# Attention and mixture of experts on one core: guard rows and a last tile loaded from its end in place of 32 fills, and another order of late shared tiles and row scatters

## The chip, the cores and the metric

The kernel runs on one core of one Trainium2 chip. The metric is the device time of one execution in microseconds; lower is better. The engines are named as in the profile: PE (TensorE), DVE (VectorE), ACT (ScalarE), POOL (GpSimd) and SP (SyncE, which here only issues DMAs).

## What is computed

For 16 sequences of 128 tokens with 256 channels, all float32, the reference computes cross attention (32 query heads, 8 key/value heads of width 8, keys and values from a context) and then a mixture of experts. Cut to what matters here:

```python
x = x + xattn(layernorm(x), ctx, ctx)
h = layernorm(x).reshape(2048, 256)
w, idx = top_k(softmax(h @ wr.T), 6)          # 32 experts, 6 a token
w = w / (w.sum(-1) + 1e-20)
# expert e takes its first C = 2*2048*6/32 = 768 tokens
ye = (silu(xe @ wg[e]) * (xe @ wu[e])) @ wd[e] # inner width 176
y = sum over a token's 6 experts of w * ye
sh = (silu(h @ sg) * (h @ su)) @ sd            # shared expert, inner width 352
x = x + y + sh
```

## The kernel before, in words

The program has three stages. All order is written out by hand: each engine has one program, and semaphores tie them together.

**Attention steps.** `steps` runs `step(b, h, u)` for b from -3 to 17. Step b holds the attention of sequence b, the preparation of later ones (`has(b, 2)`, `has(b, 3)`: layer norm and query and key parts of b + 2, statistics of b + 3) and the end of earlier ones (`has(b, -1)`: residual, second layer norm, router logits of sequence b - 1; `has(b, -2)`: top-6 choice, positions and scatter of chunk b - 2). A chunk is the 128 tokens of a sequence. `u` is b's parity and picks buffers. Inside a step PE, ACT and DVE count `kv` from 0 to 7. For chunk c, DVE makes `mk` (which experts, L1141), PE adds counts up in "pos" (L870, L871), DVE turns them into `pp` (L1187) and `slot` (L1195), the row for each of the 6 choices, and POOL copies the token number into the row buffer (L412) and issues six indirect DMAs (L416) that write the 128 rows of `rowbuf` to DRAM, in `slot_rows`. Each expert has a region of 17 blocks of 128 rows there.

The shared expert of chunks 0 to 9 is computed inside the steps. Chunks 10 to 15 ("late", `EARLY = 10`) keep their normed rows in DRAM (`n2T_d`, stored by SP at L308), and SP loads them back with `load_xs` (L271) once the last attention product (`pv`) is done, since the place in SBUF is that of the attention weights. For late chunk s, `late_gu(s)` is 24 matmuls on PE (L732), `late_tanh` two activations (L523, L528), `late_h` four DVE operations (L995 to L1005, in the buffers `pr_or_xT_sg` and `hs_or_y` in turn), `late_down(s)` six matmuls (L741) and `late_y(s)` one activation (L546); `store(s)` writes the result (SP, L329). Before the change the first, `late_gu(10)`, stands behind step 16 on PE, and `late_gu(11)` in step 17 behind `count_all` (L718), the sum over all tokens of each expert's count.

**Tables.** DVE turns the counts into a table of 128 tiles (`tables`, L1026 to L1079): for each tile its expert `etab`, the block of rows it loads `btab`, and `gone`, which sends the rows past an expert's count out of bounds. A tile that no expert needs reads a block of zeros of its own (`IDLE_BLOCK`, written once by SP at L282). Only an expert's first rows are written by the scatters, so the last tile of an expert would read rows that nobody wrote: SP writes 128 rows behind each expert's count. Each of these 32 fills reads its start from the table `ftab`:

```python
row_at = nc.values_load(ftab[0:1, e:e + 1], ...)      # L333
sp.dma_start(xe_d...[bass.ds(row_at, P), 0:XCOLS],
             rb[:, 1, 0:XCOLS]).then_inc(fill_st, 16)  # L335
```

They stand on SP behind the copy of the last token numbers (`id_ready`, L350), eight to a group with a late store between the groups, and the loads of the first expert tiles wait for all of them (L359) and for all scatters (`pair_st`).

**Expert tiles.** 128 tiles. SP loads tile i's rows (`load_rows`, L344 and L346), PE transposes them (L696), DVE copies them (L977), PE multiplies by the expert's gate and up weights (L709), ACT and DVE gate (L553, L1018), PE transposes and multiplies down (L777, L786, L788), ACT scales (L660), and POOL adds the rows to the output by indirect DMA (L487). SP runs three to four tiles ahead.

Of the kernel before, what the change touches and what calls it, by code (L numbers as in the profile page):

```python
# [27 lines left out]
I32 = mybir.dt.int32  # L28
# [26 lines left out]
IDLE_BLOCK = NEXP * REG_BLOCKS  # L55
ALL_BLOCKS = IDLE_BLOCK + 1
# [11 lines left out]
def build(nc, x, ctx, wrT, wgu, wdn0, wdn1, wsgu, wsd, out):  # L68
    xe_d = nc.dram_tensor("slot_rows", (ALL_BLOCKS, P, XROW), F32, kind="Internal").ap()
# [4 lines left out]
    with es:  # L74
# [21 lines left out]
        jcol = sb("jcol", [P, 1])  # L96
        thr = sb("thr", [P, CAP_BLOCKS])
# [64 lines left out]
        btab = qsf[0:1, MOE_TILES:2 * MOE_TILES].bitcast(I32)  # L162
        gone = qsf[:, 2 * MOE_TILES:3 * MOE_TILES].bitcast(U32)
        ftab = qsf[0:1, 3 * MOE_TILES:3 * MOE_TILES + NEXP].bitcast(I32)
# [3 lines left out]
        blk = sb("blk", [P, 1])  # L168
        blc = sb("blc", [P, 1])
# [5 lines left out]
        idle = sb("idle", [P, 1])  # L175
# [19 lines left out]
        blk_ready idle_ready blc_ready fill_ready idle_st one_ready onc_ready cce_ready nv_ready nvb_ready h_pad et_mm et_ready  # L195
# [12 lines left out]
        fill_st = sem("fill_st")  # L208
# [54 lines left out]
        def _(sp):  # L263
# [18 lines left out]
            sp.dma_start(xe_d[IDLE_BLOCK, :, :], rb[:, 0, :]).then_inc(sig["idle_st"], 16)  # L282
# [4 lines left out]
            def step(b, h, u):  # L287
# [7 lines left out]
                if has(b, 0):  # L295
# [35 lines left out]
            def fill(e):  # L331

                row_at = nc.values_load(ftab[0:1, e:e + 1], engines=(mybir.EngineType.SP,), min_val=0,  # L333
                                        max_val=NEXP * REGION - P, skip_runtime_bounds_check_because="a region's start and a count of tokens")
                sp.dma_start(xe_d.rearrange("b p c -> (b p) c")[bass.ds(row_at, P), 0:XCOLS],  # L335
                             rb[:, 1, 0:XCOLS]).then_inc(fill_st, 16)

            def load_rows(i, r):

                if not isinstance(i, int) or i >= 4:  # L340
# [3 lines left out]
                block_at = nc.values_load(btab[0:1, bass.ds(i, 1)], engines=(mybir.EngineType.SP,), min_val=0,  # L344
                                          max_val=IDLE_BLOCK, skip_runtime_bounds_check_because="a minimum with the last block")
# [944 lines left out]
```

## Time and profile before

| | us |
|---|---|
| median of 3 runs | 675.82 |
| lowest and highest | 671.22, 680.66 |
| the profiled execution | 673.6 |
| its span in the profile | 671.8 |
| mean granted TensorE clock | 0.958 of full |
| attention steps, late shared tiles and tables | about 0 to 303 |
| expert tiles | about 308 to 654 |
| last additions | about 654 to 672 |

The profile is of one execution. Times in its rows count from the start of the span, "SPq" is SP's own queue, "PEld" a weight load. PEclk is the clock that TensorE was granted: 1.00 is 2.4 GHz and 0.50 is 1.2 GHz.

### The profile page before, as it was taken

What the parts mean: (1) busy time and instruction counts of PE and PEld (TensorE: products, weight loads), DVE (VectorE), ACT (ScalarE), POOL (GpSimd) and SP (SyncE); (2) the same over time, 40 slices, a digit from 0 to 9 for tenths busy, and PEclk for the clock granted to TensorE, in tenths of its full rate; (3) what the DMA queues carried; (4) which work ended last, traced back from release to release, by engine and by line L of the source; (5) the groups of instructions that cost most, each with busy time, mean ns of one, the idle gap of its engine ahead of it and who ended that gap; (6) DMA issues with size and microseconds to landing.
All of it is one profiled execution on the core that took longest, in us unless ns stands there. A gap on an engine that the chain in (4) does not pass through costs nothing.

```text
span 671.8 us, 15483 instructions
## 1 busy us (share of the span) xinstructions
PE 600.1 (89%) x3719; PEld 404.8 (60%) x3720; DVE 319.2 (48%) x1149; ACT 334.9 (50%) x770; POOL 370.1 (55%) x489
## 2 busy tenths in 40 slices
PE   3889999999999885856999999999999999999980
PEld 2436666566664424854767777777777777777750
DVE  4657777777777753621233333333333333333320
ACT  4678777877878862112433433433433433433430
POOL 6224666666667757300556556556556556556562
PEclk9989999999998887887999999999999999999995
DMA  3334555666555565553566565666566556563206
GB/s 116 100 109 145 185 183 198 193 211 202 180 180 182 196 217 200 175 179 112 98 102 103 94 103 97 102 97 106 94 99 105 94 95 105 97 104 76 54 11 125
DMA packets 68603, 87.75 MB, mean 131 GB/s; under 512 B 14944, under 2 KB 58848, under 8 KB 68320
## 3 DMA queue, kind: packets, MB, share of 16 engines
q1 hardware_dynamic: 45216, 56.97, 27.8%
q0 software_dynamic: 23360, 30.46, 25.3%
q8 instruction: 12, 0.20, 0.1%
q14 instruction: 15, 0.12, 0.1%
HBM read 47.81 MB, written 45.84 MB: 139 GB/s over the span
## 4 chain that ended last, share of the span: by engine, by line
PE 77%; DVE 4%; ACT 4%; issue 4%; SPq 4%; POOL 2%; DMA 2%; DVEq 0%; POOLq 0%; ACTq 0%
PE ps L709 26%; PE ps L786 8%; PE ps L788 8%; PE ps L937 5%; PE ps L732 5%; PE ps L777 4%; PE ps L696 4%; PE ps L858 3%; PE ps L818 3%; PE ps L741 2%; PE ps L688 2%; PE ps L853 2%; SPq L335 2%; PE ps L825 2%; SPq L333 2%
## 5 line engine op out<-in xcount | busy, mean ns | idle before, releaser
L709 PE MATMUL ps<-wgu_s,pr_or_xT_sg 128*128 x512 | 185.2, 484 | 0.2 <-DVE pr_or_xT_sg L977 0.2
L487 POOL DMA_INDIRECT out<-qT_or_xg_yy,ixa x64 | 99.6, 1556 | 108.9 <-ACT qT_or_xg_yy L660 58.3
L1018 DVE TENSOR_TENSOR at_n2T_or_h<-pr_or_xT_sg,ps 128x176 f32<-128x176 f32 x128 | 43.3, 338 | 206.5 <-ACT pr_or_xT_sg L553 206.5
L487 POOL DMA_INDIRECT acc<-qT_or_xg_yy,ixa x64 | 99.8, 1559 | 65.7 <-ACT qT_or_xg_yy L660 46.8
L416 POOL DMA_INDIRECT slot_rows<-rowbuf,slot x96 | 94.6, 985 | 37.9 <-issue 25.4
L709 PEld LDWEIGHTS ps<-wgu_s,pr_or_xT_sg 128*128 128x128 f32 x512 | 87.1, 189 | 44.8 <-issue 2.9
L660 ACT ACTIVATE qT_or_xg_yy<-ps,wj 128x256 f32<-128x256 f32 x128 | 60.7, 474 | 100.8 <-PE ps L788 90.0
L1101 DVE TENSOR_REDUCE nm<-ps 128x4 f32<-128x512 f32 x128 | 87.5, 686 | 33.5 <-PE ps L818 29.3
L572 ACT ACTIVATE pr_or_xT_sg<-ps 128x512 f32<-128x512 f32 x128 | 75.0, 598 | 36.5 <-PE ps L858 35.4
L553 ACT ACTIVATE pr_or_xT_sg<-ps 128x176 f32<-128x176 f32 x128 | 40.7, 318 | 101.7 <-PE ps L709 101.6
L786 PE MATMUL ps<-wdn_s,n_rem_or_hT 128*128 x256 | 76.6, 381 | 0.6 <-ACT n_rem_or_hT L668 0.6
L788 PE MATMUL ps<-wdn_s,n_rem_or_hT 128*128 x256 | 76.1, 379 | 0.0
L696 PEld LDWEIGHTS ps<-idf,qT_or_xg_yy 128*128 128x128 f32 x256 | 36.1, 142 | 46.3 <-issue 32.7
L696 PE MATMUL ps<-idf,qT_or_xg_yy 128*128 128x128 f32 x256 | 49.1, 274 | 12.8 <-DMA qT_or_xg_yy<-slot_rows 12.8
L977 DVE COPY pr_or_xT_sg<-ps 128x256 f32<-128x256 f32 x128 | 53.7, 419 | 14.0 <-PE ps L696 13.8
L818 PE MATMUL ps<-kT,qT_or_xg_yy 64*128 64x128 bf16 x512 | 49.9, 232 | 5.5 <-DVE nm L1101 4.5
L788 PEld LDWEIGHTS ps<-wdn_s,n_rem_or_hT 128*128 128x128 f32 x256 | 48.6, 190 | 6.6
L853 PE MATMUL ps<-qT_or_xg_yy,kT 64*128 64x512 bf16 x128 | 48.6, 401 | 3.2 <-ACT pr_or_xT_sg L572 2.9
L777 PE MATMUL ps<-idf,at_n2T_or_h 128*128 128x128 f32 x256 | 49.0, 273 | 0.9 <-DVE at_n2T_or_h L1018 0.9
L668 ACT ACTIVATE n_rem_or_hT<-ps 128x256 f32<-128x256 f32 x128 | 48.3, 377 | 0.9 <-PE ps L777 0.9
L858 PE MATMUL ps<-mT,kvsel 64*128 64x512 bf16 x128 | 48.5, 399 | 0.0
L937 PE MATMUL ps<-pr_or_xT_sg,vx 128*32 128x512 f32 x256 | 38.2, 673 | 7.3 <-ACT pr_or_xT_sg L572 7.3
(157 smaller groups left out, 839.2 us busy)
## 6 DMA issues: line engine op xcount, KB each, us to landing
qT_or_xg_yy<-slot_rows SPq DMA_DIRECT2D x128, 146.0 KB, 2.4
wgu_s<-wgu SPq DMA_DIRECT2D x16, 704.0 KB
wdn_s<-wdn SPq DMA_DIRECT2D x32, 256.0 KB
slot_rows<-rowbuf SPq DMA_DIRECT2D x32, 146.0 KB, 1.8
xq<-x SPq DMA_DIRECT2D x16, 128.0 KB, 4.2
xr<-x SPq DMA_DIRECT2D x16, 128.0 KB, 2.3
out<-x SPq DMA_DIRECT2D x16, 128.0 KB, 2.0
n_transposed<-at_n2T_or_h SPq DMA_DIRECT2D x16, 128.0 KB
```

What stands on the lines that cost most here:

```text
L416: g.indirect_dma_start(xe_d.rearrange("b p c -> (b p) c"), bass.IndirectOffsetOnAxis(ap=slot[:, u, k:k + 1], axis=0), rb[:, u, :], None).t ...
L487: g.indirect_dma_start(acc_d[r % 2], bass.IndirectOffsetOnAxis(ap=ixa[:, r:r + 1], axis=0), yy[:, r % 4, :], None, bounds_check=T - 1, oob ...
L572: a.activation(pr[:, kv, :], ps[:, SE + kv % 2, :], ACT.Exp, scale=SCALE).then_inc(sig["expd"], 1)
L696: last = t.transpose(ps[:, XB, c * P:(c + 1) * P], xg[:, r % 4, c * P:(c + 1) * P], idf[:, :])
L709: last = t.matmul(ps[:, GB + w, 0:GU], x[:, c * P:(c + 1) * P], wgu_s[:, bass.ds(e, 1), c, :].rearrange("p a f -> p (a f)"), start=(c == 0 ...
L777: last = t.transpose(ps[:, HB + w, c * P:(c + 1) * P], hh[:, w, c * P:(c + 1) * P], idf[:, :])
L786: t.matmul(ps[:, YB + w, 0:D], hT[:, w, 0:P], wdn0_s[:, bass.ds(e, 1), :].rearrange("p a f -> p (a f)"), start=True, stop=False)
L788: t.matmul(ps[:, YB + w, 0:D], hT[:, w, P:2 * P], wdn1_s[:, bass.ds(e, 1), :].rearrange("p a f -> p (a f)"), start=False, stop=True).then_ ...
L818: last = t.matmul(ps[:, SM + kv % 2, g * S:(g + 1) * S], qT[rows, o, kv // 2, g * S:(g + 1) * S], kT[rows, o, kv // 2, :], start=True, sto ...
L858: t.matmul(ps[:, SE + kv % 2, :], kvsel[rows, kv, :], mT[rows, :], start=False, stop=True).then_inc(sig["s2"], 1)
L937: last = t.matmul(ps[VPAD * j:VPAD * (j + 1), OB, :], vx[:, u, kv, :], pr[:, kv, :], start=True, stop=True)
L1101: v.tensor_reduce(nm[:, :, kv], ps[:, SM + kv % 2, :].rearrange("p (g t) -> p g t", g=G), X, ALU.max, negate=True).then_inc(sig["rowmax"], 1)
```

## The change

Five things, in the order of the program:

1. Each expert's region now opens with 128 guard rows (`GUARD`). Counting starts behind them: `run` starts at block `17 e + 1` and not `17 e`. In the steps, behind the loads of the weights of experts 2b and 2b + 1, SP writes ones to the guard rows of these two, in three DMAs with pieces of 512, 512 and 256 bytes. That is 48 DMAs of 256 pieces each.
2. The 32 fills, their table `ftab`, the wait for the last token numbers and the zero block with its one DMA are gone.
3. Tile jr of an expert with n rows is loaded from row `region + min(128 (jr + 1), n)`, so the last tile ends at the last row written and its first rows repeat those of the tile before, or are guard rows. `gone` now drops a tile's first rows (`back` counts down) and not its last. A tile that no expert needs loads the last rows of expert 31 and drops all of them.
4. POOL issues the six scatters of a chunk as three before and three behind the statistics work of `has(b, 3)`.
5. `late_gu(10)` moves on PE from the end of step 16 to its `kv == 0`, `late_gu(11)` from step 17 to the end of step 16; `late_tanh` and `late_h` move with them. SP issues the first four loads of expert tiles ahead of the stores of chunks 14 and 15, where only that of 15 stood behind them.

```diff
+GUARD = P
-    xe_d = nc.dram_tensor("slot_rows", (ALL_BLOCKS, P, XROW), F32, kind="Internal").ap()
+    xe_d = nc.dram_tensor("slot_rows", (NEXP, REGION, XROW), F32, kind="Internal").ap()
...
-            sp.dma_start(xe_d[IDLE_BLOCK, :, :], rb[:, 0, :]).then_inc(sig["idle_st"], 16)
...
                     sp.dma_start(wdn1_s[:, bass.ds(e, 2), :], wdn1[:, bass.ds(e, 2), :]).then_inc(sig["w_in"], 16)
+                    eo = xe_d[bass.ds(e, 2), 0:GUARD, :].rearrange("e p c -> p e c")
+                    sp.dma_start(eo[:, :, 0:P], ones[:, :].unsqueeze(1).broadcast_to([P, 2, P])).then_inc(sig["guard_st"], 16)
+                    sp.dma_start(eo[:, :, P:2 * P], ones[:, :].unsqueeze(1).broadcast_to([P, 2, P])).then_inc(sig["guard_st"], 16)
+                    sp.dma_start(eo[:, :, 2 * P:XROW], ones[:, 0:XROW - 2 * P].unsqueeze(1).broadcast_to(
+                        [P, 2, XROW - 2 * P])).then_inc(sig["guard_st"], 16)
...
-            sp.wait_ge(sig["fill_ready"], 1)
-            sp.wait_ge(sig["id_ready"], B)
-            for k in range(4):
-                for e in range(8 * k, 8 * k + 8):
-                    fill(e)
-                store(EARLY + k)
-            store(EARLY + 4)
+            for s in range(EARLY, B - 2):
+                store(s)
             sp.wait_ge(sig["et_ready"], 3)
             for i in range(2):
                 sp.wait_ge(pair_st[i], 16 * TOPK * (B // 2))
-            sp.wait_ge(fill_st, 16 * NEXP)
-            sp.wait_ge(sig["idle_st"], 16)
+            sp.wait_ge(sig["guard_st"], 16 * 3 * (NEXP // 2))
             for i in range(4):
                 load_rows(i, i)
+            store(B - 2)
             store(B - 1)
...
+                if has(b, -2):
+                    scatter(b - 2, u, (0, 1, 2))
                 if has(b, 3):
                     pool.wait_ge(sig["mean1"], b + 4)
...
-                    scatter(b - 2, u)
+                    scatter(b - 2, u, (3, 4, 5))
...
+                    if kv == 0 and isinstance(b, int) and b == B:
+                        late_gu(EARLY)
...
                 if isinstance(b, int) and b == B:
-                    late_gu(EARLY)
+                    late_gu(EARLY + 1)
                 if isinstance(b, int) and b == B + 1:
                     count_all()
-                    late_gu(EARLY + 1)
                     late_down(EARLY)
...
-                    v.tensor_copy(ftab, ps[0:1, LB, 0:NEXP]).then_inc(sig["fill_ready"], 1)
...
+                    v.tensor_tensor(last[:, :], upto[:, :], cce[:, :], ALU.min).then_inc(sig["last_ready"], 1)
+                    dve.wait_ge(sig["last_ready"], 1)
+                    v.scalar_tensor_tensor(row[:, :], ej[:, :], float(REGION), last[:, :], ALU.mult,
+                                           ALU.add).then_inc(sig["row_ready"], 1)
```

On PE, from the last transposes of attention outputs in step 16 to the matmul of `count_all`, stood before (the lines of L732 are `late_gu(10)` and `late_gu(11)`, L870 and L871 are the positions of chunks 14 and 15, L888 and L900 the transposes and logits of chunk 15):

```order
L825 MATMUL ps<-idf,OT 128x128 x4
L870 MATMUL ps<-mk,before 128x32
L871 MATMUL ps<-run,ones 128x32
L888 MATMUL ps<-idf,rowbuf 128x128 x2
L900 MATMUL ps<-wr_s,at_n2T_or_h 128x32 x2
L732 MATMUL ps<-pr_or_xT_sg,wsgu_s 128x128 x8
L732 MATMUL ps<-pr_or_xT_sg,wsgu_s 96x128 x4
L870 MATMUL ps<-mk,before 128x32
L871 MATMUL ps<-run,ones 128x32
L718 MATMUL ps<-run,ones 128x32
L732 MATMUL ps<-pr_or_xT_sg,wsgu_s 128x128 x8
L732 MATMUL ps<-pr_or_xT_sg,wsgu_s 96x128 x4
```

Now the same stretch reads (L733 is the old L732, L873 and L874 the old L870 and L871, L891 the old L888, L903 the old L900, L719 the old L718):

```order
L826 MATMUL ps<-idf,OT 128x128 x4
L733 MATMUL ps<-pr_or_xT_sg,wsgu_s 128x128 x8
L733 MATMUL ps<-pr_or_xT_sg,wsgu_s 96x128 x4
L873 MATMUL ps<-mk,before 128x32
L874 MATMUL ps<-run,ones 128x32
L891 MATMUL ps<-idf,rowbuf 128x128 x2
L903 MATMUL ps<-wr_s,at_n2T_or_h 128x32 x2
L733 MATMUL ps<-pr_or_xT_sg,wsgu_s 128x128 x8
L733 MATMUL ps<-pr_or_xT_sg,wsgu_s 96x128 x4
L873 MATMUL ps<-mk,before 128x32
L874 MATMUL ps<-run,ones 128x32
L719 MATMUL ps<-run,ones 128x32
```

`late_gu(10)` went ahead of the positions of chunk 14, and `late_gu(11)` ahead of those of chunk 15 and of `count_all`.

On SP, behind the last weights, stood before:

```order
L299 DMA wdn_s<-wdn 128x512
L308 DMA n_transposed<-at_n2T_or_h 128x256
L271 DMA pr_or_xT_sg<-n_transposed 128x256 x5
L292 DMA out<-x 128x256
L308 DMA n_transposed<-at_n2T_or_h 128x256
L271 DMA pr_or_xT_sg<-n_transposed 128x256
L333 TENSOR_LOAD qs
L335 ISA
L335 DMA slot_rows<-rowbuf 128x292
L333 TENSOR_LOAD qs
```

Now, from behind the weights on, it reads (L298 to L300 are the guard rows, L310 the old L308, L269 the old L271, L331 the late stores, L339 and L342 the first tile's load):

```order
L298 DMA slot_rows<-ones 128x2x128
L299 DMA slot_rows<-ones 128x2x128
L300 DMA slot_rows<-ones 128x2x64
L310 DMA n_transposed<-at_n2T_or_h 128x256
L269 DMA pr_or_xT_sg<-n_transposed 128x256 x5
L289 DMA out<-x 128x256
L310 DMA n_transposed<-at_n2T_or_h 128x256
L269 DMA pr_or_xT_sg<-n_transposed 128x256
L331 DMA acc<-qT_or_xg_yy 128x256 x4
L339 TENSOR_LOAD qs
L342 ISA
L342 DMA qT_or_xg_yy<-slot_rows 128x292
```

The fills are gone, and three DMAs now stand between the weights and the store of the normed rows.

## Rows read from the trace of the kernel before

**Rows 1.** The page: busy time, share of the span and instructions of each engine.
```profile
PE 600.1 (89%) x3719; PEld 404.8 (60%) x3720; DVE 319.2 (48%) x1149; ACT 334.9 (50%) x770; POOL 370.1 (55%) x489
```
**Rows 2.** Chain that ended last, 273 to 308 us: start, us, what.
```profile
273.28 0.19 POOL rowbuf L412
...
303.01 1.78 DMA slot_rows<-rowbuf
...
305.39 2.17 DMA qT_or_xg_yy<-slot_rows
...
307.69 0.66 PE ps L696 x2
```
**Rows 3.** Timeline of PE, late tiles: start, us, engine line operation [idle before].
```profile
281.51 1.46 PE L741 MATMUL ps<-wsd_s,pr_or_xT_sg 128*128 128x256 f32 x6
...
286.77 2.82 PE L732 MATMUL ps<-pr_or_xT_sg,wsgu_s 128*128 128x128 f32 x24
...
293.38 1.46 PE L741 MATMUL ps<-wsd_s,hs_or_y 128*128 128x256 f32 x6
...
308.14 2.77 PE L741 MATMUL ps<-wsd_s,pr_or_xT_sg 128*128 128x256 f32 x6
...
313.39 0.44 PE L777 MATMUL ps<-idf,at_n2T_or_h 128*128 128x128 f32 x2 [0.91 <-DVE at_n2T_or_h L1018]
```
**Rows 4.** Timeline of DVE and ACT, same stretch.
```profile
272.73 0.35 DVE L1195 TENSOR_REDUCE slot<-pp 128x6 uint32<-128x192 f32 x1
...
278.27 0.28 DVE L1005 TENSOR_TENSOR pr_or_xT_sg<-pr_or_xT_sg,ps 96x128 f32<-96x128 f32 x1
...
290.93 0.39 ACT L546 ACTIVATE qT_or_xg_yy<-ps 128x256 f32<-128x256 f32 x1 [1.03 <-PE ps L741]
```
**Rows 5.** Timeline of PE in steps 16 and 17.
```profile
262.20 0.69 PE L888 MATMUL ps<-idf,rowbuf 128*128 128x128 f32 x2 [5.15 <-ACT rowbuf L596]
...
264.24 5.47 PE L732 MATMUL ps<-pr_or_xT_sg,wsgu_s 128*128 128x128 f32 x24
271.67 0.41 PE L870 MATMUL ps<-mk,before 128*128 128x32 f32 x2 [1.96 <-DVE mk L1141]
```
**Rows 6.** Timeline of SP: issue of the loads of the late rows.
```profile
255.37 2.31 SPq L271 DMA_DIRECT2D pr_or_xT_sg<-n_transposed  x5
```
**Rows 7.** Source line 271: time from issue to landing of its six loads.
```profile
DMA to landing us min/median/max: 2.1/3.0/3.8
```
**Rows 8.** Waits of SP's queue, 250 to 272 us: total, times, longest.
```profile
SPq L314 <- DMA n_transposed<-at_n2T_or_h: 2.2, 1, 2.2
...
SPq L271 <- PE ps L937: 0.9, 1, 0.9
```
**Rows 9.** The page's DMA queue of SP: packets, MB, share of 16 engines.
```profile
q1 hardware_dynamic: 45216, 56.97, 27.8%
```
**Rows 10.** Stretches: us, busy PE PEld DVE ACT POOL, PEclk, DMA share, GB/s.
```profile
168.00:169.00 1.00, 1.00 (x9) 0.85 (x8) 0.00 (x0) 1.00 (x3) 0.34 (x2) 1.00 0.00 0
...
274.00:275.00 1.00, 1.00 (x6) 1.00 (x6) 0.90 (x5) 0.00 (x0) 0.72 (x1) 0.50 0.00 0
```
**Rows 11.** Chain, 257 to 262 us: the last scatter of chunk 13 to its landing.
```profile
257.29 4.18 DMA slot_rows<-rowbuf,slot
```
**Rows 12.** Timeline of POOL and of ACT in one step of the loop.
```profile
165.75 0.23 POOL L462 COPY vx<-cb 128x64 f32<-128x64 f32 x1
...
169.17 1.10 POOL L416 DMA_INDIRECT slot_rows<-rowbuf,slot  x1 [0.84 <-POOL rowbuf L412]
...
175.64 0.96 POOL L416 DMA_INDIRECT slot_rows<-rowbuf,slot  x1 [0.30 <-issue]
177.86 0.23 POOL L423 TENSOR_SCALAR ve<-mv 128x1 f32<-128x1 f32 x1 [1.26 <-DVE mv L1174]
...
175.00 0.59 ACT L583 ACTIVATE n_rem_or_hT<-xq,nb,rs 128x256 f32<-128x256 f32 x1
```
**Rows 13.** Timeline of SP: the weight loads of the next step.
```profile
177.57 0.37 SPq L297 DMA_DIRECT2D wgu_s<-wgu  x1
```

More of the change, by code:

```diff
@@ L96, in build @@
         jcol = sb("jcol", [P, 1])
+        back = sb("back", [P, 1])
         thr = sb("thr", [P, CAP_BLOCKS])
@@ L329, in store @@
                 sp.dma_start(acc_d[1][s * P:(s + 1) * P, :], yy[:, q, :]).then_inc(ys_st[q], 16)
[L331 to L336, printed above, removed]
             def load_rows(i, r):
@@ L343, in load_rows @@
                     sp.wait_ge(sig["ixa_ready"], i - 3)
-                block_at = nc.values_load(btab[0:1, bass.ds(i, 1)], engines=(mybir.EngineType.SP,), min_val=0,
-                                          max_val=IDLE_BLOCK, skip_runtime_bounds_check_because="a minimum with the last block")
-                sp.dma_start(xg[:, r % 4, :], xe_d[bass.ds(block_at, 1), :, 0:XCOLS].rearrange("a p c -> p (a c)")
+                row_at = nc.values_load(rtab[0:1, bass.ds(i, 1)], engines=(mybir.EngineType.SP,), min_val=0,
+                                        max_val=(NEXP - 1) * REGION + CAP,
+                                        skip_runtime_bounds_check_because="a region's start and a minimum with its size")
+                sp.dma_start(xg[:, r % 4, :], xe_d.rearrange("e p c -> (e p) c")[bass.ds(row_at, P), 0:XCOLS]
                              ).then_inc(g_in[r % 4], 16)
-            sp.wait_ge(sig["fill_ready"], 1)
-            sp.wait_ge(sig["id_ready"], B)
-            for k in range(4):
-                for e in range(8 * k, 8 * k + 8):
-                    fill(e)
-                store(EARLY + k)
-            store(EARLY + 4)
+            for s in range(EARLY, B - 2):
+                store(s)
             sp.wait_ge(sig["et_ready"], 3)
@@ L404, in selector, with scatter @@
                                 pattern=[[2, KV // 2], [KPAD, 2], [0, P]], channel_multiplier=-1).then_inc(cs, 1)
-            def scatter(c, u):
+            def scatter(c, u, ks):
+                if ks[0] > 0:
+                    for k in ks:
+                        g.indirect_dma_start(xe_d.rearrange("e p c -> (e p) c"),
+                                             bass.IndirectOffsetOnAxis(ap=slot[:, u, k:k + 1], axis=0),
+                                             rb[:, u, :], None).then_inc(pair_st[u], 16)
+                    return
                 pool.wait_ge(sig["slot_ready"], c + 1)
@@ L414, in scatter @@
                 settle(pool)
-                for k in range(TOPK):
-                    g.indirect_dma_start(xe_d.rearrange("b p c -> (b p) c"),
+                for k in ks:
+                    g.indirect_dma_start(xe_d.rearrange("e p c -> (e p) c"),
                                          bass.IndirectOffsetOnAxis(ap=slot[:, u, k:k + 1], axis=0),
@@ L1183, in step @@
                     v.tensor_tensor(rem[:, :, :], n1[:, :, :], qs[:, :, 0:DH], ALU.subtract).then_inc(sig["qrem"], 1)
+                if isinstance(b, int) and b == B + 1:
+                    late_h(EARLY)
                 if has(b, -2):
@@ L1239, in step @@
                     v.max_index(tix[:, :], top[:, :], pe_[:, :]).then_inc(sig["tix_ready"], 1)
-                if isinstance(b, int) and b == B:
-                    late_h(EARLY)
                 if isinstance(b, int) and b == B + 1:
```

42 lines of the change are left out of this document (17 added, 25 removed).

## The prediction

> **What bounds the kernel now.** I read the page first. PE is busy for 600.1 of 671.8 us [rows 1], so the missing 72 us are worth looking for, and the chain of waits says where a part lies. From 273.28 us, where the last token numbers are copied, it leaves PE and runs through SP: 32 times a value load and a DMA issue, to the last fill, issued at 303.01 and landed 1.78 later. Then SP issues the first tile's load at 305.39, it lands 2.17 later, and PE begins the tiles at 307.69 [rows 2]. The timeline of PE beside it shows what these 30 us hide: six late shared tiles, of which the one of chunk 14 ends at 293.38 + 1.46 = 294.84 [rows 3]. From there PE has nothing to do for 12.85 us. Behind 307.69 PE sets the pace up to the end of the tiles, and nothing in the diff changes how much work a tile is. So every us by which the first tile starts earlier is a us of the span. The same holds for the attention steps ahead: there PE bounds, and the new DMAs and the new order on POOL cost only if they pass their slack.
>
> **The fills.** Removed are 32 value loads and 32 DMAs, and with them the wait from 303.01 on. What is late next is PE itself, at 294.84, or SP's new gate. That gate has three parts. First the store of chunk 13, behind ACT's copy for it, which ends at 290.93 + 0.39 = 291.32 [rows 4], and 0.46 for the issue (five DMAs took SP 2.31 [rows 6]). Then a table load and the issue, 0.60 (from the landing at 304.79 to 305.39), and the landing, 2.17 [rows 2]. That makes 291.32 + 0.46 + 0.60 + 2.17 = 294.55, a hair ahead of PE's 294.84. So with the fills alone the tiles start at 294.84: 12.85 us gained. The third part, the scatters' landing, is looked at below.
>
> **The late tiles' order.** Before, `late_gu(10)` takes 5.47 us at 264.24, PE then waits 1.96 for DVE's `mk`, and the positions of chunk 15 start at 271.67 [rows 5]. From `slot` of chunk 15, ended at 273.08, DVE goes through the tables and `late_h(11)` to 278.55 [rows 4]. PE does `late_gu(11)`, `late_down(10)`, `late_gu(12)` meanwhile and starts `late_down(11)` at 281.51 [rows 3]. Now PE is past both `late_gu` when it comes to the positions, so DVE becomes the bound there. I follow the new order from its start.
> - The rows that `late_gu(10)` needs are issued at 255.37 [rows 6] and land 3.0 later (2.1 to 3.8) [rows 7], at 258.4. The guard rows push this back: SP waited 2.2 us for the normed rows of chunk 14 to land and then another 0.9 for PE [rows 8], so they have 0.9 us to spare. The three guard DMAs stand ahead of that store, with 3 x 256 = 768 packets. The queue's packets took 0.278 x 16 x 671.8 / 45216 = 0.066 us each at 1260 bytes [rows 9]: 768 of them on 16 engines are 3.2 us at this price each, or 1.1 us at this price per byte (0.33 MB). I take 2.0, between them, as small packets cost less than these but not in proportion. Beyond the spare 0.9 that is 1.1 us of delay (0.2 to 2.3). Start: 259.5.
> - It takes 2.82 us at the high clock [rows 3] or 5.47 at the low one [rows 5]. Here PE waits for some 2.5 us ahead of it, and in this trace PE's clock was still at 1.2 GHz at 274 us, with PE busy, after a wait of 1.96 [rows 5, 10]. So a dip is likely inside it; I take the middle, 4.1: 263.6.
> - The positions of chunk 14, which this now holds up, take 0.6 (0.65 for the same two at 271.67, to DVE's start at 272.34), DVE's product 0.4, and from the transposes to the end of the logits it is 264.24 - 262.20 = 2.0 [rows 5]: `late_gu(11)` starts at 266.6, 2.4 later than `late_gu(10)` did, and at 4.1 ends at 270.7.
> - The positions of chunk 15 and DVE's two operations are 273.08 - 271.67 = 1.4 [rows 4, 5]: `slot` at 272.1. DVE's `mk` and `late_h(10)` fit under `late_gu(11)`.
> - Tables and `late_h(11)`: 278.55 - 273.08 = 5.5, less 0.2 for the table of fills that is gone: 277.4. `late_down(11)` starts there and not at 281.51: 4.1 us earlier.
> With both `late_gu` at the high clock and the guard rows at 0.2 this is 4.1 + 2.6 + 0.9 = 7.6 earlier; with both at the low clock and 2.3 it is 4.1 - 2.7 - 1.2 = 0.2 earlier. I keep 0.2 to 7.6 as the bounds.
>
> The rest of the late tiles follows PE unchanged, so PE is free at 294.84 - 4.1 = 290.7, and SP's gate at 294.55 - 4.1 = 290.5. The scatters: `slot` of chunk 14 comes at about 265, its six scatters take some 7.5 us and 1 to start, the six of chunk 15 the same, so the last is issued at about 281 and lands at most 4.18 later [rows 11], at 285.3, two us ahead of the store of chunk 13. First tile at 290.7 and not 307.69: **17.0 us** (13.1 to 20.5).
>
> **The clock at the start of the tiles.** After the long wait PE ran at 1.2 GHz: `late_down(15)` took 2.77 us there against 1.46 for the same six matmuls before, and the first tile's `h` is transposed at 313.39, 5.70 us after 307.69 [rows 3]. With no wait ahead I count 1.46 for the one and 0.3 for the tile's first transposes: 5.70 - (2.77 - 1.46) - 0.3 = 4.1. **1.6 us** more (0 to 1.8).
>
> **Scatters in two halves, and the guard rows in the steps.** In the loop POOL's copy `vx` ends at 165.98 and the first scatter now follows from about 167.0: it is the wait of 0.84 plus the token copy in front of it that stays. Three scatters of 1.27 us each (169.17 to 175.64 is five of them, 6.47) end at 171.0, and the scale and bias behind them take some 1.4: 172.4, where ACT wants them at 175.00. The other three end at 176.3 to 176.9, and POOL's next work waited until 177.86 for DVE [rows 12]. Both edits hide under PE; without that cover a late scale and bias would cost ACT, and then PE, each us it is late, 14 times. SP's three more issues per step take its idle time behind the weights. The DMA engines are idle at 168 to 169 us [rows 10] and the next weights are issued at 177.57 [rows 13], so 1.1 to 3.2 us more of queue ends long before. I cost both at 0, with 0 to 1 us for the short steps 12 and 13. DVE's new table operations are as many as the old, each within 0.1 us: 0.
>
> A rule of the Trainium skill speaks against the guard rows. The page "DMA: Bandwidth & Descriptors", Specifications, says that a transfer piece should have at least 512 B, since below it the DMA engine reads, modifies and writes. The third guard DMA has pieces of 256 bytes. If that doubled their price, 256 x 0.066 / 16 = 1.1 us more would stand ahead of the normed rows of chunk 14, and the forecast would be 1 us later. No row of this trace shows such small stores.
>
> **Sum.** 17.0 + 1.6 = 18.6 us off the profiled execution's 673.6: 655.0. The median of the runs is 675.82, 2.2 above the profiled one, so on that scale it is 657.2; I say 656, between the two. The bounds are 13.1 + 0 and 20.5 + 1.8: 660.5 and 651.3, which with the runs' own spread of some 5 us to each side is 650 to 664.
>
> **Rivals.**
> - *The order gains nothing.* `late_gu(10)` waits for rows that cannot be there earlier, its dip and the guard rows eat what PE's idle time gave, and only the fills' 12.85 and the clock's 1.6 stay: 673.6 - 14.5 = 659, and 660 on the runs' scale. For it: the low bound above is 0.2. Against it: PE idles 5.15 and 1.96 us in this stretch [rows 5], and some of it should be used.
> - *The steps get slower by a little.* The half scatters delay the scale and bias past ACT's need where steps are short, or SP's queue delays a load; 0.5 us in each of 14 steps is 7 us: 663. Against it is the slack of 2.6 us [rows 12].
> - *Slower than before.* The place is SP's queue: if a guard packet costs so much that the queue isn't empty when the next weights are issued, each step waits for the one before. The queue has from 168 to 177.57, 9 us [rows 10, 13]; that is reached at 9 x 16 / 768 = 0.19 us a packet, three times the 0.066 of [rows 9]. At 0.24 us it is 2.5 us over, in 14 steps 35: 656 + 35 = 691. What speaks for it is only that no row shows such packets in this number.
> - *Another gate holds the tiles.* The fills go, but the scatters of chunk 15, pushed back by the late positions of chunk 14, land at 290 and not 285; with 0.6 and 2.17 the first tile is at 293: 658. The change then doesn't bring what it says in full.
>
> **Chances.** Forecast 0.70, order gains nothing 0.14, steps slower by a little 0.08, slower 0.04, another gate 0.04. A measurement of this kernel tells about 2% from no change, here 13.5 us: below 662.3 is faster. The forecast and another gate fall there nearly whole, the first rival for two thirds: faster 0.83, within 2% 0.13, slower 0.04. The range of 650 to 664 takes in all but the slower case and the ends of the others.
>
> **What would show it.** Right: no value loads of fills; the first tile's transposes near 291, PE waiting under 1 us ahead of them; `late_down(15)` at 1.5 us; the tiles at the same period; a loop step as long as before. Each step can fail by itself: a wait of PE for the late rows over 4 us, `slot` of chunk 15 later than 273, ACT waiting for POOL's `nb` in the steps. The prediction is wrong if the steps grow, or if the tiles start later than 295.

## The result and the profile after

Side by side on one chip, four runs each, the changed kernel has a median of 656.11 us (655.33 to 656.74) and the kernel before 677.9 us (671.22 to 680.66): ratio 0.969, 95% interval 0.961 to 0.977. The profiled execution of the changed kernel took 656.7 us with a span of 654.9, against 673.6 and 671.8. Two executions of the experiments below were in a slower state, one of the kernel before in the second group (871.94 us at a granted clock of 0.655) and one of `before_late_new` (681.12 us); the ratios leave them out and the medians do not, so that the second group's 676.98 for the kernel before would be 675.12 without it.

The page of the changed kernel, engines and queues:

```profile
PE 594.7 (91%) x3719; PEld 401.6 (61%) x3720; DVE 317.8 (49%) x1148; ACT 334.4 (51%) x770; POOL 371.8 (57%) x490
...
q1 hardware_dynamic: 53520, 57.27, 29.5%
...
PE 83%; ACT 4%; DVE 3%; DMA 3%; issue 2%; POOL 2%; SPq 0%; POOLq 0%; DVEq 0%; ACTq 0%
```

PE does the same 3719 matmuls [rows 1]. The queue of SP has some 8300 packets more but only 0.3 MB more, which are the guard rows for the fills [rows 9]. The last line is the chain that ended last: SP's own queue has a share of 0% in it (4% before), and that is the fills gone.

Chain of waits of the changed kernel, where the chain of before ran through SP [rows 2]:

```profile
289.26 0.39 ACT qT_or_xg_yy L546
...
289.67 0.33 SPq L331
...
290.19 0.71 SPq L339
...
291.06 2.21 DMA qT_or_xg_yy<-slot_rows
...
293.41 0.41 PE ps L697 x2
```

From ACT's copy for the store of chunk 13 the first tile's rows take one store, one table load and one landing. The same place in PE's timeline, with `late_down(14)` and `late_down(15)` (L742):

```profile
291.72 1.46 PE L742 MATMUL ps<-wsd_s,hs_or_y 128*128 128x256 f32 x6
293.41 0.41 PE L697 MATMUL ps<-idf,qT_or_xg_yy 128*128 128x128 f32 x2 [0.23 <-DMA qT_or_xg_yy<-slot_rows]
293.65 1.46 PE L742 MATMUL ps<-wsd_s,pr_or_xT_sg 128*128 128x256 f32 x6
...
297.59 0.44 PE L778 MATMUL ps<-idf,at_n2T_or_h 128*128 128x128 f32 x2 [1.07 <-DVE at_n2T_or_h L1020]
```

PE waits 0.23 us ahead of the tiles where it waited 12.84, `late_down(15)` is back at 1.46 us from 2.77, and the first `h` comes 4.18 us after the first transposes where it took 5.70 [rows 3].

To see where the 16.9 us of span come from, I cut the execution at three instructions. The first is the last attention product, `pv` of sequence 15. Its row, of the changed kernel and then of before:

```profile
258.49 1.07 PE L939 MATMUL ps<-pr_or_xT_sg,vx 128*32 128x512 f32 x8 [0.69 <-ACT pr_or_xT_sg L572]
```
```profile
254.25 1.06 PE L937 MATMUL ps<-pr_or_xT_sg,vx 128*32 128x512 f32 x8 [0.69 <-ACT pr_or_xT_sg L572]
```

| stretch | before, us | after, us | difference |
|---|---|---|---|
| start to the last `pv` | 254.25 | 258.49 | +4.24 |
| `pv` to the first tile's transposes | 53.44 | 34.92 | -18.52 |
| from there to the first `h` | 5.70 | 4.18 | -1.52 |
| tiles and last additions | 358.4 | 357.3 | -1.1 |
| sum | 671.8 | 654.9 | -16.9 |

The attention steps, which the forecast put at nothing, gave 4.2 us away. The rest gave more than was forecast. Both are followed below: first the late stretch, then the steps.

### The profile page after: what moved, and what is told of

Read it like the earlier page. It is cut to its first block, busy times and chain, and to the rows that moved or that the text cites. A ratio compares the mean times of both kernels' runs of the same rounds, so it can differ in the third digit from the quotient of the medians.

```text
span 654.9 us, 15461 instructions
## 1 busy us (share of the span) xinstructions
PE 594.7 (91%) x3719; PEld 401.6 (61%) x3720; DVE 317.8 (49%) x1148; ACT 334.4 (51%) x770; POOL 371.8 (57%) x490
## 4 chain that ended last, share of the span: by engine, by line
PE 83%; ACT 4%; DVE 3%; DMA 3%; issue 2%; POOL 2%; SPq 0%; POOLq 0%; DVEq 0%; ACTq 0%
PE ps L710 26%; PE ps L787 9%; PE ps L789 8%; PE ps L733 6%; PE ps L939 5%; PE ps L778 4%; PE ps L697 4%; PE ps L742 3%; PE ps L859 3%; PE ps L819 3%; PE ps L689 3%; PE ps L854 2%; PE ps L826 2%; ACT pr_or_xT_sg L572 2%; PE ps L903 1%
## 5 line engine op out<-in xcount | busy, mean ns | idle before, releaser
L572 ACT ACTIVATE pr_or_xT_sg<-ps 128x512 f32<-128x512 f32 x128 | 75.0, 598 | 36.6 <-PE ps L859 35.6
L553 ACT ACTIVATE pr_or_xT_sg<-ps 128x176 f32<-128x176 f32 x128 | 40.6, 318 | 100.8 <-PE ps L710 100.8
L414 POOL DMA_INDIRECT slot_rows<-rowbuf,slot x48 | 48.4, 1009 | 23.3 <-POOL rowbuf L410 12.5
L402 POOL DMA_INDIRECT slot_rows<-rowbuf,slot x48 | 48.9, 1019 | 15.6 <-issue 15.6
L697 PEld LDWEIGHTS ps<-idf,qT_or_xg_yy 128*128 128x128 f32 x256 | 36.0, 141 | 33.7 <-issue 20.3
L979 DVE COPY pr_or_xT_sg<-ps 128x256 f32<-128x256 f32 x128 | 53.4, 417 | 0.9 <-PE ps L697 0.9
```

The lines of the kernel that those rows point to most:

```text
L572: a.activation(pr[:, kv, :], ps[:, SE + kv % 2, :], ACT.Exp, scale=SCALE).then_inc(sig["expd"], 1)
L697: last = t.transpose(ps[:, XB, c * P:(c + 1) * P], xg[:, r % 4, c * P:(c + 1) * P], idf[:, :])
```

## The late stretch, row by row

PE of the changed kernel, from `late_gu(10)` (first row) to `late_down(11)` (last row):

```profile
262.60 2.93 PE L733 MATMUL ps<-pr_or_xT_sg,wsgu_s 128*128 128x128 f32 x24 [1.67 <-DMA pr_or_xT_sg<-n_transposed]
...
267.78 2.90 PE L733 MATMUL ps<-pr_or_xT_sg,wsgu_s 128*128 128x128 f32 x24
271.62 0.41 PE L873 MATMUL ps<-mk,before 128*128 128x32 f32 x2 [0.94 <-DVE mk L1140]
...
273.38 1.94 PE L742 MATMUL ps<-wsd_s,hs_or_y 128*128 128x256 f32 x6 [0.90 <-DVE hs_or_y L1007]
275.12 4.10 PE L733 MATMUL ps<-pr_or_xT_sg,wsgu_s 128*128 128x128 f32 x24
279.84 1.46 PE L742 MATMUL ps<-wsd_s,pr_or_xT_sg 128*128 128x256 f32 x6
```

Both moved `late_gu` ran at the high clock, 2.9 us each, and the dip that the forecast laid on them came one later, in `late_gu(12)` with 4.10. PE waited 1.67 us for the late rows and for nothing else there. The new idle time stands lower, ahead of the positions of chunk 15: 0.94 us for `mk`. DVE's timeline says why:

```profile
270.59 0.19 DVE L1121 MEMSET at_n2T_or_h<- 128x160 f32 x1 [1.26 <-DMA n_transposed<-at_n2T_or_h]
271.10 0.47 DVE L1140 TENSOR_REDUCE mk<-oh 128x32 f32<-128x192 f32 x1
...
273.54 0.35 DVE L1196 TENSOR_REDUCE slot<-pp 128x6 uint32<-128x192 f32 x1
```

DVE clears the pad of the buffer from which SP stores the normed rows of chunk 15, and waits 1.26 us for that store. Three rows of the chain show it and the two DMAs ahead of `late_gu(10)`: the store of chunk 14, the late rows, the store of chunk 15.

```profile
256.13 4.25 DMA n_transposed<-at_n2T_or_h
...
260.46 2.10 DMA pr_or_xT_sg<-n_transposed
...
267.28 3.22 DMA n_transposed<-at_n2T_or_h
```

## The steps, row by row

A step's length is here the time between ACT's copies into `mT`, of which each step has one. The middle of the loop keeps its 15.26 us a step. Step 13 takes 19.6 us instead of 13.9 and step 14 13.1 instead of 12.1. What stands ahead of step 13 is 1.2 us shorter (step 12 took 13.0 us instead of 13.9), and so is what lies behind step 14, by 1.3: together the 4.2 us. In step 13 ACT writes the normed rows of a new chunk into `rowbuf` (L596) and must first see the six scatters of chunk 10 landed, which read that buffer. ACT, then POOL's last of these scatters, then SP's first weight load, all of the changed kernel:

```profile
226.98 0.60 ACT L596 ACTIVATE rowbuf<-x,nb,rs 128x256 f32<-128x256 f32 x1 [4.46 <-DMA slot_rows<-rowbuf,slot]
...
220.74 0.96 POOL L402 DMA_INDIRECT slot_rows<-rowbuf,slot  x1 [0.30 <-issue]
...
220.49 0.44 SPq L294 DMA_DIRECT2D wgu_s<-wgu  x1
```

The scatter took 6.15 us from issue to landing (4.18 in [rows 11]). The kernel before issues the same last scatter at the same time, and there ACT came to `rowbuf` at 224.02 and did not wait:

```profile
224.02 0.60 ACT L596 ACTIVATE rowbuf<-x,nb,rs 128x256 f32<-128x256 f32 x1
...
220.71 0.96 POOL L416 DMA_INDIRECT slot_rows<-rowbuf,slot  x1 [0.30 <-issue]
```

Behind the wait PE has nothing to do and its clock falls. The stretches of the changed kernel at the wait's end, with the columns of [rows 10]:

```profile
226.00:227.00 1.00, 0.00 (x0) 0.00 (x0) 0.00 (x0) 0.02 (x1) 1.00 (x1) 0.79 1.03 367
227.00:228.00 1.00, 0.37 (x2) 0.29 (x2) 0.00 (x0) 1.00 (x2) 0.70 (x2) 0.50 1.07 330
```

PE is idle in the first at a granted clock of 0.79 and at 0.50 (1.2 GHz) in the second, while the DMA engines are full. The kernel before issues the first weights of this step later against the last scatter: at 221.61, 0.90 us behind it, where they now go 0.25 us ahead of it. Which part of the change makes that wait is what most of the experiments ask.

## The experiments

They ran in three groups, each on one chip beside the kernel before, with its median in the table. Every run is timed. "Wait" is ACT's at L596 in step 13 of the profiled execution, "pv" the last attention product there, "tile 1" the first tile's transposes.

| run | median, us | before, us | ratio (95%) | wait | pv | tile 1 |
|---|---|---|---|---|---|---|
| `after_again` | 659.09 | 675.18 | 0.975 (0.968 to 0.983) | 3.18 | 261.22 | 294.89 |
| `late_old` | 660.82 | 675.18 | 0.978 (0.969 to 0.987) | 2.80 | 256.09 | 295.24 |
| `scatter_whole` | 654.66 | 675.18 | 0.968 (0.959 to 0.977) | 1.29 | 256.46 | 290.38 |
| `guards_early` | 656.92 | 675.18 | 0.973 (0.964 to 0.981) | 2.85 | 257.60 | 292.58 |
| `weights_early` | 653.33 | 676.98 | 0.963 (0.958 to 0.968) | 0.26 | 253.81 | 290.35 |
| `guards_early_whole` | 656.53 | 676.98 | 0.965 (0.958 to 0.972) | 5.39 | 261.55 | 297.95 |
| `before_late_new` | 673.0 | 676.98 | 0.996 (0.989 to 1.003) | 0.86 | 252.89 | 305.55 |
| `best` | 653.32 | 676.98 | 0.961 (0.956 to 0.966) | 2.57 | 256.78 | 291.32 |
| `weights_wait` | 653.75 | 679.98 | 0.963 (0.955 to 0.970) | 3.15 | 258.48 | 291.98 |
| `guards_twice` | 660.28 | 679.98 | 0.973 (0.965 to 0.981) | 5.71 | 260.05 | 297.12 |
| `before_again` | 672.36 | 679.98 | 0.990 (0.982 to 0.997) | 0.66 | 254.12 | 307.48 |
| `late_old_whole` | 658.29 | 679.98 | 0.970 (0.960 to 0.979) | 0.16 | 256.26 | 297.16 |

**`before_again`**: the kernel before, unchanged.

> The kernel before once more, for the state of step 13 in another profile. If ACT's wait for the scatters of chunk 10 belongs to the change, step 13 takes 13.8 to 14 us again and no wait shows. If it comes and goes with the clock in step 12 in either kernel, a step 12 of 13.0 us goes with a wait of over 2 us and a long step 13 here too, and the time of such an execution is 676 or more.

It measures 0.990 against itself, with an interval that leaves 1 out. So a ratio's interval is too narrow for 1% here, and two variants whose ratios differ by 0.01 are not told apart. I hold to that below. The profile ends as the first one did, with tile 1 at 307.48 behind an idle PE (12.12 us). Step 12 took 13.8 us here, so this run can't say what the kernel before does when step 12 is as short as the 13.0 us of the changed kernel.

**`after_again`**: the changed kernel, unchanged.

> The changed kernel once more, as the mark for the others on the same chip: 656 us, with the interval between ACT's mT copies of steps 13 and 14 at 19.6 us (13.9 before the change) and the first expert tile near 293.4 us.

The loss in step 13 is there again (step 18.3 us, ACT's wait 3.18), though step 12 took 13.8 us this time. ACT's row in step 13, and SP's first weight load, 0.44 us behind the last scatter (220.65):

```profile
226.38 0.60 ACT L596 ACTIVATE rowbuf<-x,nb,rs 128x256 f32<-128x256 f32 x1 [3.18 <-DMA slot_rows<-rowbuf,slot]
...
221.09 0.48 SPq L294 DMA_DIRECT2D wgu_s<-wgu  x1
```

 From pv to tile 1 it takes 33.7 us, against 34.9 and before's 53.4.

**`late_old`**: the new order of the late tiles is undone on PE, ACT and DVE. PE's part:

```diff
-                    if kv == 0 and isinstance(b, int) and b == B:
-                        late_gu(EARLY)
...
-                    late_gu(EARLY + 1)
+                    late_gu(EARLY)
...
                     count_all()
+                    late_gu(EARLY + 1)
```

> Only the order of the late shared tiles on PE, ACT and DVE is put back. Theory of the prediction: the new order is worth 4 us (0.2 to 7.6), so 660. From the trace after, late_down(11) starts 21.4 us behind the last attention product and not 27.3, so rather 5.9: 662. Rival (the order gains nothing, since late_gu(10) waits for its rows): 656, the same as the changed kernel. The three late stores stay ahead of the first tile loads in either.

From pv to tile 1 it takes 39.2 us, 4.2 more than the changed kernel and 5.5 more than its second profile. The medians, 1.7 us apart, don't tell it: the order's worth is read from the profiles alone.

**`before_late_new`**: the other way round, the kernel before with only the new order of the late tiles; the fills stay.

> The kernel before with only the new order of the late tiles; fills stay. The fills start behind the last token numbers, and slot of chunk 15 comes about 3 us earlier against the last attention product, so if the fills set the end the tiles start 0 to 3 us earlier: 673 to 676, the same by measurement. Rival (the late tiles' order is worth its 6 us by itself, whatever the fills do): 670.

PE's timeline, with the last `late_down` ahead of the tiles in the first row:

```profile
287.06 1.46 PE L742 MATMUL ps<-wsd_s,hs_or_y 128*128 128x256 f32 x6
305.55 0.66 PE L697 MATMUL ps<-idf,qT_or_xg_yy 128*128 128x128 f32 x2 [17.03 <-DMA qT_or_xg_yy<-slot_rows]
```

PE is done 35.6 us after pv (288.52) where before it was 40.6 (294.84): the order gives 5.0 us. And PE then waits 17.03 us instead of 12.84. Nearly all of the order's gain goes into the wait for the fills: it exists only once they are gone.

**`late_old_whole`**: the fills are replaced by guard rows, and nothing else: the late order is undone as in `late_old`, and the scatters are in one piece.

> Fills out, guard rows in, late tiles and scatters in the old order: the first and second part of the change alone. The prediction's parts give 12.85 us for the fills and 1.6 for the clock, so 14.5 us less than before: 660 to 663. late_old (with the split) took 660.8 at the median, so the split adding nothing means 661, and 654 to 656 would mean that the split costs 5.

The median is 21.7 us below before's of its group and 14.1 below that of `before_again`. From pv to tile 1 it takes 40.9 us where before took 53.4: 12.5 us for the fills alone, where the forecast had 12.85. (`late_old`, which differs from this run only in the split, took 39.2, so such a stretch moves by 1.7 us between two profiles.)

**`scatter_whole`**: the changed kernel with each chunk's six scatters in one piece behind the statistics work.

```diff
-                if has(b, -2):
-                    scatter(b - 2, u, (0, 1, 2))
...
-                    scatter(b - 2, u, (3, 4, 5))
+                    scatter(b - 2, u, (0, 1, 2, 3, 4, 5))
```

> Only the split of the six scatters is undone. Theory A (the guard rows' packets, not the split, delay the landing of the scatters of chunk 10, for which ACT waits 4.5 us in step 13): step 13 stays long, 656 or slower by up to 1. Theory B (the split brought the wait): step 13 falls back to 13.9 us and the time to 651. Theory C (the split is what keeps POOL's scale and bias in time elsewhere, or starts scatters earlier): slower by 1 to 5, as the scatters end later and so land behind more of the queue.

The wait fell to 1.29 us, step 13 to 14.1 and the median by 4.4. By itself this speaks for the split as the cause. Step 12 took 13.8 us, as in `after_again`; the last scatter was issued at 219.72 and the first weights at 220.26, 0.54 us behind it.

**`guards_early`**: the guard rows are all written in steps 0 to 11 (six experts in steps 0 and 1, two in each later one), so that none stands beside the short steps.

```diff
+                if not isinstance(b, int) or b in (0, 1):
+                    e, ne = (6 * b, 6) if isinstance(b, int) else (2 * b + 8, 2)
```

> All guard rows are written in steps 0 to 11 (six experts each in steps 0 and 1), none in steps 12 to 15. Theory A (guard packets beside the weights delay the scatters' landing in step 13 and the normed rows' landing in step 15): ACT's wait in step 13 falls from 4.5 us to under 1, the step to about 14 us, and the time by 4 to 6 us, to 650 to 652. Theory B (the weights are issued earlier against the scatters, and alone do it): the wait stays over 3 us and the time at 656.

ACT still waits 2.85 us with no guard row within a step of it. The guard packets are not needed for the wait.

**`guards_early_whole`**: both at once.

> guards_early with the scatters unsplit as well. If scatter_whole's short step 13 (14.1 us against 17.9 to 19.6 in the four profiles with the split) is due to the split being undone, the step is short here too, 14 us, and the time near 652 to 655. If it was one lucky profile, the step is at 18 us. If the guard rows delay the normed rows of chunk 14, PE's wait for late rows in step 16 (1.7 us after the change) falls to 0.9 or less here.

If the split were the only cause, this had to be free of the wait, and it has 5.39 us of it, in a step of 20.5. So there is a cause besides the split. It doesn't take the split out, since the two runs without it differ in step 12: 13.0 us here, with the first weights issued 0.27 us ahead of the last scatter, and 13.8 in `scatter_whole`. One profiled execution alone tells little about an edit here; they have to be sorted by the length of step 12 first, as is done below.

**`weights_early`**: as `guards_early`, and the weights of the experts with them, so that SP loads none in steps 12 to 15. The scatters stay split.

> All weights of the experts and all guard rows are moved in steps 0 to 11 (six experts each in steps 0 and 1), so that no weight or guard packet runs in steps 12 to 15; the scatters stay split. Theory (the scatters of chunk 10 land late because the weights' packets share the DMA engines with them; guards_early showed that the guard rows don't matter): ACT's wait in step 13 goes from 3 to 4.5 us to under 0.5, the interval of step 13 from 18 to 13 or 14 us, and the time from 656 to 659 down by 4 to 6 us. Rival (the split itself delays the landing, whatever else runs): the wait and the step stay as they are, and the time too.

ACT's row in step 13:

```profile
223.45 0.60 ACT L596 ACTIVATE rowbuf<-x,nb,rs 128x256 f32<-128x256 f32 x1 [0.26 <-DMA slot_rows<-rowbuf,slot]
```

The last scatter of chunk 10, issued at 220.65, landed in 2.7 us, pv is 4.7 us earlier than in the changed kernel, and step 13 is 13.8.

**`weights_wait`**: SP waits for the scatters of chunk 10 before it loads the weights of step 13.

```diff
+                if isinstance(b, int) and b == 13:
+                    sp.wait_ge(pair_st[0], 16 * TOPK * 6)
```

> The changed kernel with one wait more on SP: the weights and guard rows of step 13 are issued only once the scatters of chunk 10 have landed. Theory (those scatters' last packets share the DMA engines with the weights issued within 0.5 us of them): ACT's wait in step 13 falls from 3.2 to 5.4 us to at most 1, the interval of step 13 from 18 to 20 us to 14, the time from 658 to 653. Rival (the landing is late for another reason, as in the run best, where ACT waited 2.6 us with no weights about): the wait stays at 2.5 us or more.

ACT, and SP's first weight load:

```profile
225.59 0.60 ACT L598 ACTIVATE rowbuf<-x,nb,rs 128x256 f32<-128x256 f32 x1 [3.15 <-DMA slot_rows<-rowbuf,slot]
...
225.52 0.35 SPq L296 DMA_DIRECT2D wgu_s<-wgu  x1
```

No weight stood beside the scatters of chunk 10, the last of which was issued at 220.65, and it still took 4.9 us to land. The kept trace has each DMA packet and each count of the semaphore, and tells why. Of the 16 counts that make a landing, 15 had come by 223.11 us, and the last came at 225.50. Between them one packet of 16,384 bytes, of the queue that the page names "q8 instruction", ran from 223.33 to 224.29, and the last two data packets of the scatter began at 224.28 and 224.81. By these times they stood behind it on one DMA engine (the trace doesn't name the engine). Without that packet ACT would have waited some 0.7 us, an estimate from the start of its idle time at 222.44 to the 15th count. So two things lengthen the landing: weights beside the scatter (6.15 us in the changed kernel), and, in this run, a packet of another queue.

**`guards_twice`**: every guard row is written a second time, to a tensor of its own that nobody reads.

> Every guard row is written a second time, to a tensor of its own, right behind the first: 48 DMAs more with 12,288 more packets. The prediction put guard rows at 0 in the steps, with at most 1.1 to 3.2 us of queue per step, and at 1.1 us (0.2 to 2.3) ahead of the late rows. Then loop steps stay at 15.3 us, the late rows come another 1 to 3 us later, and the time rises by 1 to 3 us, to 659 to 661. Rival (guard packets lengthen the steps): loop steps above 15.5 us and 662 or more.

PE ahead of `late_gu(10)`:

```profile
265.34 1.01 PE L739 MATMUL ps<-pr_or_xT_sg,wsgu_s 128*128 128x128 f32 x3 [2.85 <-DMA pr_or_xT_sg<-n_transposed]
```

768 more packets ahead of the normed rows of chunk 14 cost PE 1.2 us (2.85 against 1.67), and the loop's steps stay at 15.3 us. That is the size the forecast gave one set of guard rows, 1.1. What the first set cost is not clear of the spread: the late rows are issued 1.97 us behind pv in the changed kernel, but 1.13 in `scatter_whole`, with the same guard rows, and 1.12 in the kernel before. The Trainium skill, "DMA: Bandwidth & Descriptors", Specifications, gives 512 B as the smallest transfer for the full rate, with a read-modify-write below it; only one of the three DMAs has such pieces, and no run here takes it apart from the other two.

**`best`**: as `weights_early`, with the scatters in one piece, and with DVE's clearing of the pad, which had waited 1.26 us, moved behind the tables:

```diff
-                if isinstance(b, int) and b == B + 1:
-                    dve.wait_ge(sig["nt_st"], 16 * B)
-                    v.memset(hh[:, :, FF:D], 0.0).then_inc(sig["h_pad"], 1)
...
+            dve.wait_ge(sig["nt_st"], 16 * B)
+            v.memset(hh[:, :, FF:D], 0.0).then_inc(sig["h_pad"], 1)
```

> weights_early, the scatters unsplit, and the wait for the last normed rows with the clearing behind it moved on DVE from the start of step 17 to behind the tables (DVE waited 1.3 us there after the change). If step 13 loses its wait (5 us), step 16's wait for the scatters of chunk 13 shortens (up to 2 us) and slot of chunk 15 comes 1 us earlier: 648, between 645 and 652. If the gate of the first tile's load then holds, nothing of the last part is gained: 650.

```profile
225.01 0.60 ACT L594 ACTIVATE rowbuf<-x,nb,rs 128x256 f32<-128x256 f32 x1 [2.57 <-DMA slot_rows<-rowbuf,slot]
```

The wait in step 13 is back, at 2.57 us, with neither weights nor guard rows near, and the DMA engines move nothing in its last 2 us (columns as in [rows 10]):

```profile
223.00:225.00 2.00, 0.31 (x4) 0.00 (x0) 0.37 (x1) 0.00 (x0) 1.76 (x9) 1.00 0.00 0
```

It is the same packet as in `weights_wait`: the scatter's last data packet ended at 222.72, 15 of its 16 counts had come by 223.04, a packet of the queue "q8 instruction" ran from 222.72 to 223.89, and the last count came at 224.92. In `weights_early` that packet came at 225.16, behind the landing. The median is that of `weights_early`, 653.3. Both lie clearly below before, by 3.7 to 3.9%. Below the changed kernel (656.1 and 659.1 in its two measurements) they lie by 0.6 to 1.4% of ratio, which by `before_again` is not settled.

## Why the prediction came out as it did

**The time.** Forecast 656.0, measured 656.11; 18.6 us off the profiled execution were forecast and 16.9 measured. The closeness of the first pair is in part luck, in two ways. The steps lost 4.2 us that were put at 0, and the late stretch and the tiles gained 2.5 more than forecast. And the forecast added 1.0 us for the runs' median over the profiled execution, where the changed kernel's median lies 0.6 us below it.

**The fills: right.** Next to be late are PE and SP's gate, as worked out, there 0.3 us apart with PE last; now SP's is last, and PE waits 0.23 us for it (0.15 to 0.26 in all eleven profiles without fills). Past `late_down(11)` PE takes as long as before (281.51 to 294.84, now 279.84 to 293.18), and 18.5 - 5.9 = 12.6 us are the fills' part, against 12.85. `before_late_new` shows the fills as the gate, `late_old_whole` shows their removal alone carrying most of the gain. The last scatter is issued at 282.8, ahead of the store of chunk 13 at 289.7, and is no gate.

**The late order: the mechanism right, the size low.** `late_down(11)` stands 21.35 us behind pv where it stood 27.26: 5.9 us, not 4.1, and inside the bounds of 0.2 to 7.6. Over all fourteen profiles it stands 19.9 to 23.4 us behind pv with the new order and 25.7 to 27.9 with the old one, without overlap; the forecast's 23.15 lies within the first. So the gain is clear of the spread, and the gap between 4.1 and 5.9 is not. Term by term against the forecast: `late_gu(10)` starts at pv + 4.1 and not 5.25, since the late rows landed in 2.10 us where 3.0 was taken, and were issued 0.85 us later than before where 1.1 was taken. The two `late_gu` took 2.9 each and not 4.1, since the clock did not fall there. That was luck more than the shorter wait: in other profiles `late_gu(10)` took 3.9 to 4.6 us after waits of 0.25 to 0.46 us, 2.9 after waits of 0.77 to 1.67, and 5.5 after 2.85 (`guards_twice`). That made 4.3 us by the end of `late_gu(11)`. Of these 2.5 were lost again, 1.8 of them at `slot` of chunk 15 (3.2 us behind `late_gu(11)` and not 1.4): the forecast said that `mk` and `late_h(10)` fit under `late_gu(11)`, but overlooked that DVE first waits for the store of chunk 15 (1.26 us). `slot` ended at 273.89, later than the 273 that the forecast named as a sign of this step failing.

**The clock at the tiles: right.** 1.5 us against 1.6.

**The steps: this is the step that failed.** "I cost both at 0, with 0 to 1 us for the short steps 12 and 13." The profiled execution lost 4.2 us up to pv, with 5.7 us lost in step 13 alone, and by the forecast's own sign it is wrong if the steps grow. The reasons given for the 0 hold where they were looked at: loop steps of 15.26 us before and after, and no late scale and bias on POOL. What was not looked at is the way back of the scatters: not when POOL issues the last one, which in step 13 is at 220.7 in both kernels, but how long ahead of ACT's need for the buffer it lands. Before, that slack was nearly nothing: 224.02 with no wait in one profile, 0.66 us of wait in the other.

What decides the wait is which packets reach the DMA engines first. A scatter has 32 data packets. The table sorts all fourteen profiles by when the weights of step 13 come; times are in us from the issue of the last scatter of chunk 10, a minus means ahead of it, and "middle packet" is the start of that scatter's middle data packet in the kept trace.

| profiles | step 12 | scatters | first weights issued | first weight packet | middle packet | ACT's wait |
|---|---|---|---|---|---|---|
| changed kernel, `guards_early_whole`, `guards_twice` | 13.0 | split, whole, split | -0.28 to -0.25 | 1.2 to 1.4 | 4.4 to 5.0 | 4.46 to 5.71 |
| `after_again`, `late_old`, `guards_early` | 13.8 | split | 0.44 to 0.45 | 1.6 | 3.7 to 3.8 | 2.80 to 3.18 |
| `scatter_whole`, `before_late_new`, `before_again` | 13.8 | whole | 0.54 to 0.59 | 1.8 to 2.2 | 1.9 to 2.1 | 0.66 to 1.29 |
| `late_old_whole`, kernel before | 13.9 | whole | 0.86 to 0.90 | 2.4 to 2.5 | 2.4 | 0 to 0.16 |
| `weights_early` | 13.8 | split | none | none | 1.9 | 0.26 |
| `best`, `weights_wait` | 13.0 | whole, split | none, 4.87 | none, 5.8 | 1.7 | 2.57, 3.15 |

Where the first weight packet started by 1.6 us, the scatter's data went behind the weights; where it started from 1.8 us on, or there was none, they began first. The last row of the table is the "q8 instruction" packet; it also held the last count in `guards_early_whole` and `guards_twice`, by 1.4 and 1.7 us. Two things move the order. One is the clock in step 12, in the changed kernel and then in `after_again`, the same program:

```profile
210.00:212.00 2.00, 1.40 (x19) 0.74 (x16) 1.91 (x5) 2.00 (x5) 1.60 (x7) 1.00 0.95 367
```
```profile
210.00:212.00 2.00, 2.00 (x14) 0.90 (x11) 1.79 (x5) 1.17 (x4) 1.47 (x7) 0.50 0.95 318
```

In the five profiles with a step 12 of 13.0 us the granted clock stayed at 1.00 (2.4 GHz) through it, in the nine others it was 0.50 in a part of it. At the high clock step 12 is 0.8 us shorter, while POOL's train of scatters is not, so SP's weights come 0.7 us and ACT's need 0.8 us sooner against the last scatter. The other is the split: with step 12 at 13.8 us, the weights follow the last scatter by 0.44 us with it and by 0.54 or more without it, and the waits are 2.80 to 3.18 against 0 to 1.29, three profiles against five.

So with the low clock in step 12 the wait of about 3 us came with the split; with the high clock the weights went ahead whatever the split. The order of the packets is read from the traces, but no run was made to move it by 0.1 us alone. The changed kernel's own profile is of the second kind, and no kernel with fills was profiled in it: whether that one waits there too is open, and with it how much of the 4.2 us belongs to the change. Open is also why the clock falls in step 12 of one execution and not of another, and why step 14 took 15.0 us in `scatter_whole` and `late_old_whole` (12.1 to 13.6 in the kernels with fills), so that pv came at 256.1 us or later in ten of the eleven profiles with guard rows and at 252.9 to 254.3 in the three without.

**The tiles and the end: 1.1 us gained that the forecast did not have.** The matmuls are the same; no run looks into it.

**The rivals.** "The order gains nothing" falls by `late_old` and `before_late_new`. "The steps get slower by a little" came nearest: it had 7 us over 14 steps, and 4.2 were lost, mostly in one of the short steps that it named. Its mechanism was another: not POOL's scale and bias, nor a load in every step, but the landing of the scatters. "Slower than before" needed 0.19 us a packet; twice the packets left the loop's steps at 15.3 us. "Another gate" did not appear.

## What to carry to other kernels

When a serial chain on an otherwise idle queue ends last, taking it out is worth the distance to whatever is late next, so work out that second one first; a better order on the engine ahead of it is worth nothing until the chain is gone. For each store or scatter beside which a change puts new traffic, read how long before the next writer of its buffer it lands, not only when it is issued, and which other DMA is issued within a us of it: 0.1 us between the two went with some 2 us of wait here. Before one profile is held against another, look whether the clock was the same in the steps ahead. And time the unchanged kernel against itself before believing a difference of 1%.

## What the runs showed of the hardware

- The last scatter of chunk 10, 128 rows, took 2.7 us to land with no weights beside it (`weights_early`), 3.2 and 3.9 us where its data packets began ahead of the weights (`late_old_whole`, `scatter_whole`), and 5.3 to 7.4 us in six profiles where they went behind them (changed kernel 6.15, with weights issued 0.25 us ahead).
- A single packet of 16 KB of the queue "q8 instruction", 1.0 to 1.2 us long, held back the last of the 16 counts of a landing by 1.4 to 2.4 us in four profiles, in `best` with the DMA engines otherwise idle.
- The steps' lengths move between executions of one program: step 12 of the changed kernel took 13.0 us in one, at a granted clock of 1.00 throughout, and 13.8 in the other, with 0.50 in a part of it. The execution with the faster step 12 then had the longer step 13 (19.6 against 18.3 us).
